# The third attention layer and the q, k, v projection as one stage in a graph network kernel

**Profiler page.** The page is one execution under the profiler, slowest core; times in us unless marked ns, Lnnn a source line. Parts: engine busy times, 40 slices in busy tenths (PEclk is TensorE's granted clock), DMA queues, the critical chain, the costliest instruction groups (busy, mean ns, idle before and its releaser), DMA issues. The chain is left out here.

```text
span 5457.6 us, 108793 instructions
## 1 busy us (share of the span) xinstructions
PE 5041.5 (92%) x24194; PEld 3588.1 (66%) x24194; DVE 4698.7 (86%) x14482; ACT 1975.4 (36%) x6836; POOL 1695.5 (31%) x1610
## 2 busy tenths in 40 slices
PE   4999799999899999989999979999999889999999
PEld 3777577777677777756666645555555557666666
DVE  7998699999899999968888867777777679999998
ACT  2565355555455555521111122222222222222222
POOL 0001444444254444445555400000000044344432
PEclk9999799999999999989999989999999989999999
DMA  4666455555445555457777745555555477777775
GB/s 133 208 220 202 128 158 157 158 157 158 134 145 158 157 157 158 154 166 241 241 241 241 226 152 182 172 181 174 178 177 176 157 245 250 247 247 251 251 249 181
DMA packets 927321, 1032.64 MB, mean 189 GB/s; under 512 B 77432, under 2 KB 844320, under 8 KB 927144
## 3 DMA queue, kind: packets, MB, share of 16 engines
q1 hardware_dynamic: 838376, 897.74, 50.7%
q0 software_dynamic: 88768, 133.02, 8.2%
HBM read 743.14 MB, written 418.35 MB: 213 GB/s over the span
## 5 line engine op out<-in xcount | busy, mean ns | idle before, releaser
L1085 POOL DMA_INDIRECT kept_rows<-table,gat_place x784 | 812.7, 1037 | 935.7 <-DVE gat_mean L1167 633.8
L1887 PE MATMUL qkv_product<-w_qkv,qkv_hidden_t 128*128 128x256 f32 (+1 forms) x3136 | 1081.1, 488 | 0.0
L1956 POOL DMA_INDIRECT kept_rows<-kv_table,dot_place x392 | 426.0, 1087 | 1846.7 <-DVE dot_place L2028 1255.0
L1282 PE MATMUL gat_p_next<-kept_w_gat,gat_mean_t 128*128 128x280 f32 x3136 | 881.6, 404 | 0.0
L1887 PEld LDWEIGHTS qkv_product<-w_qkv,qkv_hidden_t 128*128 128x128 f32 x3136 | 565.9, 190 | 232.0 <-issue 188.4
L1282 PEld LDWEIGHTS gat_p_next<-kept_w_gat,gat_mean_t 128*128 128x128 f32 x3136 | 577.8, 190 | 151.1 <-DVE gat_mean_t L1174 41.1
L1778 DVE TENSOR_TENSOR qkv_rows<-qkv_product,b_qkv_row 128x256 f32<-128x256 f32 (+1 forms) x784 | 399.9, 552 | 274.8 <-PE qkv_product L1887 272.0
L1421 POOL DMA_INDIRECT kept_rows<-table,gat_place x392 | 427.2, 1090 | 379.2 <-DVE gat_x_rows L1507 175.0
L1264 PE MATMUL gat_p_sum<-kept_rows,gat_onehot 128*128 128x264 f32 x1568 | 504.7, 404 | 20.0 <-DVE kept_rows L1151 3.1
L1347 ACT COPY gat_out_rows<-gat_p_next 128x264 f32<-128x264 f32 x784 | 296.5, 378 | 606.0 <-PE gat_p_next L1282 606.0
L1338 ACT ACTIVATE gat_mean_t<-gat_p_mean,kept_b_col 128x128 f32<-128x128 f32 x1568 | 494.3, 371 | 52.0 <-PE gat_p_mean L1273 45.5
(11 more groups left out here) (258 smaller groups left out, 9537.6 us busy)
## 6 DMA issues: line engine op xcount, KB each, us to landing
kept_rows<-table SPq DMA_DIRECT2D x168, 896.0 KB, 5.3
table<-gat_out_rows SPq DMA_DIRECT2D x112, 924.0 KB, 4.3
kv_table<-qkv_rows SPq DMA_DIRECT2D x56, 1792.0 KB, 9.4
table<-order_rows_out SPq DMA_DIRECT2D x56, 924.0 KB, 4.3
q_table<-qkv_rows SPq DMA_DIRECT2D x56, 924.0 KB, 4.3
dot_q_rows<-q_table SPq DMA_DIRECT2D x56, 924.0 KB, 9.0
x<-gat_x_rows SPq DMA_DIRECT2D x56, 896.0 KB, 5.0
dot_own_v<-kv_table SPq DMA_DIRECT2D x56, 896.0 KB, 9.8
```

What stands on the lines that cost most here:

```text
L1085: pool.indirect_dma_start(rows[:, a.s, b, 0, :], None, table_in, bass.IndirectOffsetOnAxis(place[:, a.s, b:b + 1], 0), bounds_check=N - 1, ...
L1282: last = nc.tensor.matmul(p_next[q][:, 0:WCOLS], mean_t[:, ring(a, b), c, :], k.w_gat[:, layer + 1, c, :], start=(c == 0), stop=(c == 1))
L1887: last = nc.tensor.matmul(product[m][out][:, 0:cols], hidden_t[:, r, c, :], w[:, c, :], start=(c == 0), stop=(c == 1))
L1956: pool.indirect_dma_start(rows[:, a.s, b, 0:KV], None, kv_table, bass.IndirectOffsetOnAxis(place[:, a.s, b:b + 1], 0), bounds_check=N - 1, ...
```

**Starting point.**

- time, median of three runs: 5,459.01 us
- the profiled execution: 5,459.3 us, span 5,457.6 us
- TensorE busy: 5,041.5 us (92%)
- VectorE busy: 4,698.7 us (86%)
- ScalarE busy: 1,975.4 us (36%)
- third attention layer, from and to: 2,390 to about 3,155 us
- projection, from and to: about 3,160 to 4,370 us

**Task.**

```python
h = jnp.maximum(_layernorm(x, axis=-1), 0.0)
x = x + _L0_gnn_ref(h, src, dst, W, al, ar, b)
h = jnp.maximum(_layernorm(x, axis=-1), 0.0)
x = x + _L1_gnn_ref(h, src, dst, Wq, bq, Wk, bk, Wv, bv, Wo, bo)

# one layer of L0 (8 heads of 32)
h = (x @ W).reshape(N_NODES, HEADS, HEAD_DIM)
e = leaky_relu(el[src] + er[dst], 0.2)
a = segment_softmax(e, dst)
out = segment_sum(h[src] * a[:, :, None], dst) + b

# L1
q = (h @ Wq.T + bq) * scaling
k = h @ Wk.T + bk
v = h @ Wv.T + bv
s = einsum('edh,edh->eh', q[row], k[col])
out = segment_sum(segment_softmax(s, row) * v[col], row) @ Wo.T + bo
```

**Patch.** The two stages become one, `last_gat_and_qkv`. Each engine's program for a block now holds the projection of block n and the attention work of block n + 11 (`LEAD`), placed between the pieces of the projection; the first 11 blocks of attention come ahead of the loop. x2 stays in SBUF for the projection and is stored too. The PSUM banks are dealt anew: two for the attention sums instead of four, one each for the transposes, the q product and the kv product. `weigh_own` and `average` run two blocks ahead of the attention's place instead of one. The outputs are stored in halves of a batch (four and three blocks). The loop leaves eight batches to code outside of it instead of four. Elsewhere only semaphores are shared, and the branch for crowded graphs keeps the old projection.

```diff
-SUMS = 4
+SUMS = 2
+LEAD = 11
+HALVES = ((0, 4), (4, BATCH))
...
+        p_hidden, p_q, p_kv = (s.ps(n, [P, 512]) for n in ("p_hidden", "p_q", "p_kv"))
...
+        def beside(gat, a, b, after):
+
+            to, c = divmod(b + LEAD, BATCH)
+            if after >= to:
+                gat(a.plus(to), c, after - to)
...
+            def take_q(a, b):
+                n, _ = a.n(b)
+                g = half(b)
+                if b == HALVES[g][0]:
+                    dve.wait_ge(qkv_stored[g], a.i * 32)
+                dve.wait_ge(q_multiplied, n + 1)
+                dve.tensor_tensor(q_out[:, g, b - HALVES[g][0], 0:F], p_q[:, 0:F], bias[:, 0:F], ALU.add).then_inc(q_taken, 1)
+
+            def take_kv(a, b):
+                n, _ = a.n(b)
+                g = half(b)
+                dve.wait_ge(kv_multiplied, n + RG)
+                dve.tensor_tensor(kv_out[:, g, b - HALVES[g][0], :], p_kv[:, 0:2 * F], bias[:, F:3 * F], ALU.add).then_inc(kv_taken, 1)
...
+            def gat(a, b, after):
...
+                ahead(weigh, a, b, 4, after)
...
+                ahead(weigh_own, a, b, 2, after)
+                if b == 3 and after >= 2:
+                    soft.take_larger(dve, a.plus(2), logits, a.i + 3)
+                if b == 4 and after >= 3:
+                    hot.make(dve, a.plus(3))
+                ahead(average, a, b, 2, after)
+                statistics(a, b)
+                if b == BATCH - 1:
+                    variance(a)
...
             def batch(a, after):
                 for b in range(BATCH):
...
+                    take_q(a, b)
+                    beside(gat, a, b, after)
+                    if b == 3 and after >= 1:
+                        scale(a.plus(1))
+                    take_kv(a, b)
+                    multiply_own(a, b)
+                    sum_own(a, b)
...
             def add_up(a, b):
-                n, _ = a.n(b)
+                n, q = a.n(b)
                 pe.wait_ge(messages, n + 1)
 
                 pe.wait_ge(averaged, n + (AHEAD + 1 - SUMS))
...
+            def multiply(a, b):
+                n, _ = a.n(b)
+                pe.wait_ge(hid_copied, n + 1)
+                pe.wait_ge(q_taken, n + 1)
+                for c in range(2):
+                    last = nc.tensor.matmul(p_q[:, 0:F], hidden_t[:, (a.h * BATCH + b) % RG, c, :], w[:, c, 0:F],
+                                            start=(c == 0), stop=(c == 1))
+                last.then_inc(q_multiplied, 1)
+                pe.wait_ge(kv_taken, n + 1)
+                for c in range(2):
+                    last = nc.tensor.matmul(p_kv[:, 0:2 * F], hidden_t[:, (a.h * BATCH + b) % RG, c, :], w[:, c, F:3 * F],
+                                            start=(c == 0), stop=(c == 1))
+                last.then_inc(kv_multiplied, 1)
+
+            def gat(a, b, after):
+                ahead(add_up, a, b, 3, after)
...
             def batch(a, after):
                 for b in range(BATCH):
...
+                    ahead(turn_hidden, a, b, 1, after)
+                    beside(gat, a, b, after)
+                    multiply(a, b)
...
+            dot_layer(nc, k, by_src, q_table, kv_table, x2, out)
```

More of the change, by code:

```diff
@@ L244, in sort_and_project @@
         ready_there, there, ready_back, back = (s.sem(n) for n in ("ready_there", "there", "ready_back", "back"))
[L245 to L249, removed]
+        compared, rows_found, asked, passed = (s.sem(n) for n in ("compared", "rows_found", "asked", "passed"))
+        sorted_, dealt, dealt_turned, dealt_taken, flagged, flags_summed, walled = (s.sem(n) for n in (
+            "sorted", "dealt", "dealt_turned", "dealt_taken", "flagged", "flags_summed", "walled"))
+        fetched, listed, stored = k.pool_dma[0:3]
+        fetched_before, listed_before, stored_before = k.pool_count[0:3]
         block = ctx.enter_context(nc.Block())
@@ L326, in _ @@
                                                 bounds_check=2 * P + 1, oob_is_err=False).then_inc(fetched, 16)
-            k.pool_count[0] += 16 * NG * BC * 2
+            for i, n in enumerate((16 * NG * BC * 2, 64, 64)):
+                k.pool_count[i] += n
             pool.wait_ge(walled, 1)
@@ L1395, in last_gat_layer @@
         p_sum = [s.ps(f"p_sum{i}", [P, 512]) for i in range(SUMS)]
+        w = s.sb("w_qkv", [P, 2, 3 * F])
+        bias = s.sb("b_qkv_row", [P, 3 * F])
+        stats = s.sb("stats", [P, BATCH, 6])
+        mv = s.sb("mv", [P, BATCH, 2])
+        rstd = s.sb("rstd", [P, 2, BATCH])
+        move = s.sb("move", [P, 2, BATCH])
+        hidden = s.sb("hidden", [P, RG, F])
+        hidden_t = s.sb("hidden_t", [P, RG, 2, P])
+        own = s.sb("own", [P, F])
+        q_out = s.sb("q_out", [P, 2, HALVES[0][1], QROW])
+        kv_out = s.sb("kv_out", [P, 2, HALVES[0][1], 2 * F])
+        p_hidden, p_q, p_kv = (s.ps(n, [P, 512]) for n in ("p_hidden", "p_q", "p_kv"))
+        weights, stats_ready, variances, roots, inverted, scaled, hid, hid_turned, hid_copied = (s.sem(n) for n in (
+            "weights", "stats_ready", "variances", "roots", "inverted", "scaled", "hid", "hid_turned", "hid_copied"))
+        q_multiplied, kv_multiplied, q_taken, kv_taken, own_product, own_summed = (s.sem(n) for n in (
+            "q_multiplied", "kv_multiplied", "q_taken", "kv_taken", "own_product", "own_summed"))
+        qkv_stored = [s.sem(f"qkv_stored{i}") for i in range(2)]
         (placed, spread, own_ready, summed_er, logits, messages, summed, own_weighed, averaged,
@@ L1405, in last_gat_layer, with half, over, lead @@
         turns = NBATCH // RG
-        def sums(a, b):
-            return p_sum[(a.h * BATCH + b) % SUMS]
+        def half(b):
+            return 0 if b < HALVES[1][0] else 1
+        def over(eng, first, batch):
+            first()
+            looped = NBATCH // RG - 2
+            with eng.Fori(0, looped) as turn, eng.register() as number:
+                for h in range(RG):
+                    eng.reg_mov(number, turn * RG + h)
+                    i = eng.snap(number, min_val=0, max_val=looped * RG - 1)
+                    batch(Batch(turn, h, i), 2 * RG)
+            for h in range(2 * RG):
+                batch(Batch(looped, h), 2 * RG - 1 - h)
+        def beside(gat, a, b, after):
+            to, c = divmod(b + LEAD, BATCH)
+            if after >= to:
+                gat(a.plus(to), c, after - to)
+        def lead(gat):
+            for n in range(LEAD):
+                gat(Batch(0, n // BATCH), n % BATCH, 2 * RG)
         each_er = p_er[:, 0:BATCH * 2 * HEADS].rearrange("p (b c) -> p b c", c=2 * HEADS)
@@ L1439, in load_x, with store_x @@
                 sp.wait_ge(stored[a.s], a.round * 16)
+                sp.wait_ge(hid, a.i * BATCH)
                 load_nodes(sp, x, x_rows[:, a.s], a.i, x_loaded[a.s], last)
-            def store(a):
+            def store_x(a):
                 sp.wait_ge(averaged, (a.i + 1) * BATCH + AHEAD)
@@ L1445, in store, with store_half @@
                              x_rows[:, a.s]).then_inc(stored[a.s], 16)
+            def store_half(a, g):
+                lo, hi = HALVES[g]
+                sp.wait_ge(own_summed, a.i * BATCH + hi)
+                nodes = bass.ds(a.i * (BATCH * P) + lo * P, (hi - lo) * P)
+                sp.dma_start(q_table[nodes, :].rearrange("(b p) f -> p b f", p=P), q_out[:, g, 0:hi - lo, :]).then_inc(qkv_stored[g], 16)
+                sp.dma_start(kv_table[nodes, :].rearrange("(b p) f -> p b f", p=P), kv_out[:, g, 0:hi - lo, :]).then_inc(qkv_stored[g], 16)
             def first():
@@ L1451, in first @@
                     load_own(Batch(0, h))
-                for h in range(2):
+                sp.dma_start(w[:], w_qkv.rearrange("(c p) n -> p c n", p=P)).then_inc(weights, 16)
+                sp.dma_start(bias[:], b_qkv.rearrange("(o n) -> o n", o=1).to_broadcast([P, 3 * F])).then_inc(weights, 16)
+                sp.wait_ge(hid, (RG - 1) * BATCH)
+                for h in range(3):
                     load_x(Batch(0, h))
+                store_x(Batch(0, 0))
+                load_own(Batch(0, RG))
+                soft.load_walls(sp, Batch(0, RG))
             def batch(a, after):
[L1456 to L1463, removed]
+                if after >= 3:
+                    load_x(a.plus(3), after == 3)
+                if after >= 1:
+                    store_x(a.plus(1))
+                if after >= 1 + RG:
+                    load_own(a.plus(1 + RG))
+                    soft.load_walls(sp, a.plus(1 + RG))
+                for g in range(2):
+                    store_half(a, g)
+            over(sp, first, batch)
             for h in range(RG):
                 sp.wait_ge(stored[h], 16 * turns)
+            for g in range(2):
+                sp.wait_ge(qkv_stored[g], 32 * NBATCH)
         @block.vector
@@ L1507, in average, with statistics @@
-                dve.tensor_tensor(x_rows[:, a.s, b, :], sums(a, b)[:, 0:F], rows[:, a.s, b, 1, 0:F],
-                                  ALU.add).then_inc(averaged, 1)
```

(174 more changed lines are left out.)

15 lines of the change are left out of this document (7 added, 8 removed).

**Predicted.** The prediction took a chain of four pieces and two handovers to bound each fused block: 11 blocks at 1.95, 381 at 5.12 and 11 at 2.99 us make 2,005 against 1,967 us, so 5,498 us, range 5,405 to 5,560.

**Outcome.** New time over old: 1.0257, so slower.

The fused kernel takes 5,599.0 us (median of four executions, 5,595.2 to 5,603.2), against 5,458.8 us before: a ratio of 1.0257, 95% interval [1.0239, 1.0275]. It is slower by about 140 us; the forecast was 5,498 us, with a range up to 5,560.

The account below looks back on a forecast made before the run.

Parts of the forecast that it names:

- the steady block: One block of the fused stage, attention and projection together: forecast 5.12 us, against 4.94 us in the two stages.
- the sum around it: Fused stage: 11 blocks at 1.95, 381 at 5.12, 11 at 2.99 us; 2,005 us against 1,967, about 40 us slower.
- The chain: In each fused block, four pieces one after the other: 1.75, 1.04, 0.42 and 1.72 us, 4.93 us before handovers.
- the two handovers: Passing work between VectorE and TensorE in each fused block: each between nothing and 0.13 us, bringing 4.93 to about 5.12.
- lead and tail: Fused stage's ends: 11 blocks of attention alone at 1.95 us each, and 11 of projection alone at 2.99 us each.
- the forecast's 1,967 us: Attention layer and projection before the change: 392 blocks of both, 1,937 us, plus a seam with TensorE idle about 30 us.

**Why the forecast of slower was right, and its size wrong.**

The mechanism and the price of the steady block were right. What failed is the sum around it: it let every block of the fused stage run at the steady pace, took the first 11 at the pace of the old layer, and put every change outside of the fused stage at nothing. These three terms measured 40, about 30 and 46 us.

**The chain was right, and its price too.** The forecast said that in the fused stage four pieces stand one behind another in each block (TensorE's attention work, the q product, VectorE's addition of the q bias, which is called take_q and empties the only q bank, and VectorE's attention work up to average), 5.12 us against 4.94 us for the two stages. A regular batch of seven blocks takes 35.9 us, 5.13 us a block. The pieces come out singly too: in the regular blocks from 2,900 to 3,900 us TensorE's attention work took 1.74 us (forecast 1.75), the q product 1.10 (1.04), take_q 0.42 (0.42), VectorE's attention work 1.76 (1.72), and the two handovers 0.10 together. For these the forecast had taken 0.19 between bounds of nothing and 0.26, without a reason; that this and the other small misses cancel is luck.

This chain is the main cause of the slower kernel. With take_q moved behind VectorE's attention work, and nothing else changed, a batch takes 31.2 to 32.0 us, TensorE is busy about 99% of the time, VectorE's wait for the q product falls from 329 to 13 us, and the kernel takes 5,375.5 us instead of 5,599.0, less than the 5,463.4 of the kernel before in the same series. The fusion itself was not slow; one wait in the wrong place made it so. The Trainium skill's page "Perfetto Trace Analysis" says in "Matmuls" that independent groups should rotate through PSUM banks so that emptying one overlaps the next group's matmuls. The trace shows what it costs where that overlap is missing, TensorE's sum waited 165 us for the average that had to free one of its two banks; with take_q moved the same two banks were enough, and that wait was 30 us. More banks for the sums should cut the chain at that other place; this was not tried.

**What the sum left out: the turns of the loop, 40 us.** The forecast took all 381 blocks at the steady pace. At each of the loop's 11 turns VectorE stood still 2.8 to 3.3 us with no releaser in the trace (32.9 us in all), and TensorE's clock fell to 1.2 GHz for a few microseconds behind the gap. Those batches took 39.0 to 40.8 us instead of 35.9, 40 us in all. The attention layer before shows no such standstill in the list of VectorE's waits. With the loop written out the long batches vanished, but the others rose to 36.2 to 36.6 us, so the stage won back only 20.6 us; why they are longer is open. The Trainium skill's page "Runtime: NRT & Kernel Launch" says in "Instruction fetch mechanics" that a taken branch whose target is outside the two pages held forces a fetch before execution goes on, and that this is one reason why kernels prefer full unrolling. The trace agrees on the first: in each of the 11 gaps the queue that loads program code moved one packet of 8 KB, and VectorE went on 1.3 to 1.8 us after its end. In the old attention layer, which has no such gap, no program code was moved from 2,600 to 3,100 us, and with the loop written out the gaps are gone. On the second the gain here was half of the cost.

**What the sum mis-sized: lead and tail, about 30 us.** The 11 blocks of lead, attention work alone ahead of the fused loop, were put at 1.95 us each, 21 us, the steady pace of the old attention layer. From the first average to the first take_q passed 45.4 us (2,396.3 to 2,441.7). The old layer's own first 11 blocks had taken 29.4 us, so the steady pace was too short for a start in any case; that the two sum banks make the rest, with a batch of 20.2 us where the old layer has 13.1, was not tested. The last 11 blocks, where the projection runs alone, were put at 33 us; from the take_q of the first of them to the dot product layer passed 39.9 us, of which 12 lie behind the last take_q.

**What the forecast did not see: the dot product layer, 46 us.** It was taken as unchanged, since its code is. Its time went from 1,090.7 to 1,136.7 us. At its 12 turns VectorE stood still 36.1 us before and 47.0 after, and behind the gap TensorE's clock fell at all 12 turns, before at 4. The stretches at one turn of the kernel before, where the clock holds, and of the kernel after, where it falls (columns: us, busy us and records of TensorE, its weight loads, VectorE, ScalarE and GpSimd, granted clock, DMA share, GB/s):

```profile
4639.00:4642.00 3.00, 2.52 (x14) 1.63 (x13) 0.23 (x1) 1.06 (x4) 0.00 (x0) 1.00 0.73 252
4642.00:4645.00 3.00, 1.36 (x4) 0.59 (x4) 2.97 (x10) 0.37 (x2) 0.00 (x0) 1.00 0.37 126
4645.00:4648.00 3.00, 2.92 (x15) 2.26 (x16) 3.00 (x12) 0.37 (x1) 1.00 (x1) 1.00 0.95 268
```

```profile
4745.30:4748.30 3.00, 1.58 (x10) 0.89 (x8) 0.03 (x1) 0.86 (x2) 0.00 (x0) 1.00 0.89 301
4748.30:4751.30 3.00, 1.36 (x4) 0.61 (x5) 3.00 (x10) 0.17 (x1) 0.00 (x0) 1.00 0.06 21
4751.30:4754.30 3.00, 2.98 (x11) 1.91 (x12) 2.45 (x9) 0.00 (x0) 1.00 (x1) 0.56 0.90 302
4754.30:4757.30 3.00, 3.00 (x9) 2.27 (x8) 2.14 (x9) 0.54 (x2) 1.00 (x1) 0.50 1.05 355
```

Before, TensorE was busy 3.88 of the 6 us around this turn and kept 2.4 GHz; after, 2.94 of 6 us, and the clock went to 1.2 GHz (0.50). The length of the gap alone does not decide it: before the change one turn with a gap of 3.03 us lost the clock, and one with 3.30 kept it. Where the clock falls for 6 us or more, the batch behind the turn's own is long too (20.4 to 21.9 us against 17.8 of a regular one); where it holds, it is not. So the 46 us are 11 in the batches with a turn, 31 in the batches behind them, and 4 at the ends of the layer.

That the code ahead of the loop can do this is shown: 86 more instructions ahead of the same loop, in the same fused kernel, brought the layer from 1,136.7 to 1,107.1 us, 43 to 1,126.3 (one execution each), and 6 of the 12 batches behind a turn came close to regular with 86. That all of the 46 us come from there is not shown: the kernel before, with only the code around its stages rearranged as in the fused kernel, took 1,104.3 us for the layer, and no place that was tried in the fused kernel brought it back to 1,090.7. What in the place decides it is open.

**The terms together.** The forecast had the fused stage 38 us longer than the two stages; it was 100.7. To the 38 come 40 for the turns, 24 for the lead, 7 for the tail and 4 for a longer way to the first block; off come 7, as the blocks without the turns took 5.10 us instead of 5.12, and 5, by which the two stages before, from their first finished block on, took longer than the forecast's 1,967 us. That makes 101; with 46 for the dot product layer, and 3 less in the stages ahead, it is the 144 us between the profiled executions. The stated range reached 62 us above the forecast, for the steady block; it had no room for these terms together.

**What to carry to other kernels.**

When two loops are merged into one program per engine, write down for each engine which wait comes first in an iteration: a wait for the other engine's last piece, put ahead of work that does not need it, makes the two engines take turns. Here one line behind instead of ahead of that work was worth 223 us of 5,599. A forecast built on the steady block also needs terms for the start, the end and the turns of its loops, here 40 us for 11 turns and about 30 for both ends. And a layer whose code is unchanged still has to be compared in the trace when the code ahead of it has changed: here its time rose by 46 us.

**What was not expected of the hardware.**

The dot product layer, with the same code on the same data, took 1,090.7 us in the kernel before, 1,104.3 in that kernel with only the code around its stages rearranged, and 1,136.7 in the fused kernel, which came down to 1,126.3 and 1,107.1 with 43 and 86 more instructions ahead of the loop. VectorE's standstill over its 12 turns was 36.1, 37.8, 47.0, 44.4 and 38.5 us, in the same order: 11 us of standstill went with 46 us, 31 of them in batches that ran behind a fall of TensorE's clock. In each of the 12 gaps of the kernel before and of the fused kernel one packet of the queue that loads program code was on its way. TensorE also did the fused block's work in 4.5 us, with take_q moved, although its busy time in the two stages before added up to 4.6 us.
